# Filler products on TensorE between the two layers of an eight-core graph kernel

### What does this kernel compute?

```python
# layer 0, per batch item: H = 4 heads, Dh = 64, chunks of 256 keys
scores = clip(einsum('bhnd,bhjcd->bhnjc', q, kc) / sqrt(Dh), -10, 10)
scores = where(mask == 0, -10.0, scores)
attn = softmax(scores, axis=-1)                 # within a chunk
ctx = einsum('bhnjc,bhjcd->bhnd', attn, vc)     # summed over chunks
out = layernorm(ctx @ Wo.T + bo + x) * gamma + beta
x = _layernorm(x + out)
# layer 1
h = einsum('bnf,fo->bno', x, W)
s1, s2 = h @ a1, h @ a2
e = leaky_relu(s1[:, :, None] + s2[:, None, :], 0.2) + (1 - adj) * -1e9
out = einsum('bnm,bmo->bno', softmax(e, axis=-1), h)
x = _layernorm(x + out)
```

### What was edited?

A helper `keep_busy(dst, count)` issues `count` products of the 128 x 128 identity (bfloat16) with 512 columns of `limit` into a bank of PSUM that nobody reads before it is started anew. It is called at four places: 20 products behind `spread_first`, 4 behind the last block's `gat_h`, 6 behind `prime(0)`, and 3 behind each of the four shifts of the first two steps. Two waits come with it: one for the reads of the first 12 tiles of `h` (new), and that for all 16 (moved ahead of `spread_none`). Nothing else changes.

```diff
--- before.py
+++ after.py
@@ -1453,6 +1453,11 @@
                     if u == 12:
                         mix_T(n, 0)
 
+            def keep_busy(dst, count):
+
+                for i in range(count):
+                    pe.matmul(dst, lhsT=identb[:, :], rhs=limit[:, 0, blk(0)], start=True, stop=True)
+
             def prime(i):
 
                 if i == 1:
@@ -1579,14 +1584,18 @@
             gat_h(1, (3,))
             gat_h(2)
             spread_first()
+            pe.wait_ge(h_read, (NB - 1) * NT + AHEAD)
+            keep_busy(Sf[:, 0, :], 20)
             for h in range(2):
                 x1T(NB - 1, h)
             gat_h(NB - 1)
+            keep_busy(C[:, 1, :], 4)
             run_transpose(0)
             prime(0)
+            pe.wait_ge(h_read, MT + AHEAD)
+            keep_busy(Sf[:, 0, :], 6)
             spread_none()
             prime(1)
-            pe.wait_ge(h_read, MT + AHEAD)
             for k in range(NB * CH + GLAG):
                 n, j = divmod(k, CH)
                 if n < NB - 1 and j == TRANSPOSE_AT:
@@ -1596,6 +1605,8 @@
                 for h in range(2):
                     if k < NB * CH:
                         shift(k, h)
+                    if k < GLAG:
+                        keep_busy(Sf[:, 0, :], 3)
                     if k >= GLAG:
                         gat_sum(k - GLAG, h)
```

### What did one profiled run look like?

How to read it: one execution, slowest core, us unless ns; L and a number is a source line. 1 busy time by engine, 2 the same in 40 slices (tenths; PEclk the granted TensorE clock), 3 DMA queues, 4 the chain that set the end, 5 groups by cost and what they waited for, 6 DMA issues and landing times.

```text
span 489.9 us, 12324 instructions; the slowest of 8 cores (487.1 to 489.9 us)
## 1 busy us (share of the span) xinstructions
PE 437.5 (89%) x5211; PEld 317.8 (65%) x5211; DVE 401.1 (82%) x712; ACT 317.5 (65%) x405; POOL 350.2 (71%) x299
## 2 busy tenths in 40 slices
PE   4998999999999989999899999888549999999992
PEld 3564766777776757776667767576317776676781
DVE  2546799999989898999999999979888799784734
ACT  2345867868548868659677557455346867969770
POOL 1342869888898899898897898879734465564661
PEclk9999999999999999999999999999667999999998
DMA  6999501560001034112211010000100000100102
GB/s 170 171 133 138 79 2 22 111 88 1 3 2 44 3 44 88 23 27 42 26 21 44 1 46 1 1 28 17 44 0 1 2 1 1 44 1 0 45 1 86
DMA packets 17238, 19.66 MB, mean 40 GB/s; under 512 B 1312, under 2 KB 15648, under 8 KB 17184
## 3 DMA queue, kind: packets, MB, share of 16 engines
q0 software_dynamic: 7488, 8.39, 12.4%
q1 hardware_dynamic: 9696, 10.49, 7.8%
HBM read 23.07 MB, written 2.10 MB: 51 GB/s over the span
## 4 chain that ended last, share of the span: by engine, by line
PE 48%; DVE 27%; ACT 9%; POOL 8%; issue 5%; DMA 1%; POOLq 0%; ACTq 0%; DVEq 0%
PE R L1372 9%; PE S L1341 9%; DVE probs L871 9%; PE S L1295 5%; POOL prest L477 5%; PE R L1295 4%; DVE R L1055 3%; PE S L1491 3%; PE S L1490 3%; PE S L1492 3%; PE R L1368 3%; ACT probs L642 3%; DVE st L907 2%; PE R L1369 2%; PE R L1469 2%
## 5 line engine op out<-in xcount | busy, mean ns | idle before, releaser
L477 POOL TENSOR_TENSOR prest<-probs 128x1024 f16<-128x1024 f32 x96 | 182.7, 1917 | 40.4 <-ACT probs L642 40.0
L642 ACT ACTIVATE probs<-probs,lift 128x1024 f32<-128x1024 f32 x128 | 145.5, 1148 | 80.6 <-DVE probs L871 80.2
L871 DVE SCALAR_TENSOR_TENSOR probs<-S,limit 128x1024 f32<-128x1024 f32 x128 | 151.2, 1213 | 2.1 <-PE S L1341 1.8
L1341 PE MATMUL S<-Q,K 64*128 64x512 f16 x768 | 96.4, 378 | 10.0 <-DVE probs L871 8.8
L1368 PE MATMUL R<-V,probs 128*128 128x65 f16 x768 | 100.7, 194 | 4.1 <-DVE osb L898 1.6
L1368 PEld LDWEIGHTS R<-V,probs 128*128 128x128 bf16 x768 | 83.6, 113 | 29.9 <-issue 18.2
L1369 PE MATMUL R<-V,probs 128*128 128x64 f16 x768 | 100.6, 194 | 0.0
L1370 PE MATMUL R<-V,prest 128*128 128x65 f16 x768 | 99.4, 192 | 0.0
L1372 PE MATMUL R<-V,probs 128*128 128x65 f32 x512 | 89.7, 288 | 0.0
L1372 PEld LDWEIGHTS R<-V,probs 128*128 128x128 f32 x512 | 76.7, 190 | 0.0
L248 POOL TENSOR_TENSOR prest<-probs 128x1024 f16<-128x1024 f32 x24 | 45.4, 1893 | 39.0 <-ACT probs L750 39.0
(11 more groups left out here) (173 smaller groups left out, 768.1 us busy)
## 6 DMA issues: line engine op xcount, KB each, us to landing
limit<-adj POOLq DMA_DIRECT2D x12, 512.0 KB, 12.8
xin<-x SPq DMA_DIRECT2D x5, 512.0 KB, 4.0
Q<-x1t SPq DMA_DIRECT2D x4, 512.0 KB, 2.9
out<-x1t SPq DMA_DIRECT2D x3, 512.0 KB, 3.2
probs<-x SPq DMA_DIRECT2D x2, 512.0 KB, 10.1
Q<-adj POOLq DMA_DIRECT2D x4, 256.0 KB, 4.2
x1t<-x SPq DMA_DIRECT2D x1, 512.0 KB, 8.9
WTh<-adj POOLq DMA_DIRECT2D x2, 256.0 KB, 4.1
```

Source lines behind the costliest of these rows:

```text
L477: pool.tensor_tensor(prest[:, t % SLOTS, :, :], probs[:, t % SLOTS, :, :], pbf[:, t % SLOTS, :, :], ALU.subtract).then_inc(pool_rest_made, 1)
L642: act.activation(probs[:, t % SLOTS, :, :], probs[:, t % SLOTS, :, :], ACT.Exp, scale=1.0 / SC, bias=lift[:, 0:1]).then_inc(exped, 1)
L871: dve.scalar_tensor_tensor(probs[:, t % SLOTS, :, :], S[:, t % 2, :, :], -CLIP, limit[:, tile(t), blk(n)].unsqueeze(1).to_broadcast([P, 2, ...
L1341: last = pe.matmul(S[:, t % 2, e, :], lhsT=K[rows_e, kk, o, m * P:(m + 1) * P], rhs=Q[rows_e, n, qk * FT + o, :], start=(kk, qk) == passes ...
```

### What were the times without the change?

| | |
|---|---|
| time, median of 3 runs | 493.68 us (492.42 to 493.74) |
| the profiled execution: its time / span of its slowest core | 491.72 us / 489.9 us |
| spans of the eight cores | 487.1 to 489.9 us |
| busy in the span | TensorE products 89%, VectorE 82%, GpSimd 71%, ScalarE 65% |
| chain that ended last, by engine | TensorE 48%, VectorE 27%, ScalarE 9%, GpSimd 8% |
| mean granted TensorE clock | 0.971 of full |

### What happened to the run time?

The kernel now needs 0.66% less time.

The kernel with the fillers takes 490.09 us (median of 5 runs, 488.04 to 491.23), beside 493.3 us for the kernel before (5 runs). The ratio is 0.9934, with a 95% interval of 0.9907 to 0.9962: a gain of 0.7%, or 3.2 us. A few executions of the kernel before and of the one without the 20 fillers had a lower granted clock on the four cores of one die (means of 0.84 to 0.93 of full) and took 506 to 529 us; no median or ratio here counts them.

The account below looks back on a forecast made before the run. Between the layers it took half-clock TensorE products as the bound, with VectorE limiting the gains: 1.8 + 0.4 + 1.5 = 3.7 us turned 493.7 into 490.0 us, plus 0.3 us gave 490.3 us, range 488.4 to 492.6 us.

Parts of the forecast that it names:

- h at full clock: Last 24 products of h: 5.11 us on the chain become 2.55 us; VectorE's four maxima then set the end, gaining 1.8 us.
- Short links: From the last maxima to the first shifts: 0.43 against 0.21 us per 512-column product, two or three on the path, gaining 0.4 us.
- First sums: First row of weighted sums, 24 products from 367.9 to 372.9 us: TensorE saves 2.5 us, 1.5 us counted, as sums outrun ScalarE and VectorE.
- The fillers fit the wait: Ahead of the last rows' transposes: 20 fillers of 0.21 us take 4.3 us and fit the 5.49 us gap, costing nothing.
- strongest way to slower: Clock falls during the 20 fillers: 8.6 us instead of 4.3, transposes 3 us late, gains lost, 496.7 us; slower given 0.06.
- 0.3 us for a clock that falls at the shifts: Around the first diagonals the clock may fall again; the 12 fillers then take 0.43 us each, delaying shifts: 0.3 us added.

### Why was the prediction right?

The main cause of the measured gain is TensorE's clock. The fillers keep it at 1.00 where it was 0.50 in the kernel before, in two places: at the last 24 products of h, and at the first weighted sums of layer 1. The fillers are 20 in front of the last rows' transposes, 4 behind the last products of h, 6 behind the first priming product and 12 behind the first four shifts. With all fillers taken out and the two new waits left in, the clock is 0.50 again and the kernel takes 492.99 us, ratio 1.000 to before; with all of them it takes 490.09 us, ratio 0.9934. What the clock gives back arrives only as far as VectorE, the next limit, lets it.

The prediction was 490.3 us with a range of 488.4 to 492.6 us, worked out from 493.7 us (three runs of the kernel before, where five gave 493.3 us); measured were 490.09 us. Point by point:

- **h at full clock, 1.8 us.** The prediction halved 5.11 us of products and let VectorE's four maxima set the end. Measured: the step from the low part of the last rows to the last maximum went from 6.12 to 4.47 us, 1.65 us. The limit it named is the one in the trace: after the change the maxima follow one another without a wait, and only the first tile's 0.84 us of products is on the chain. With the 20 fillers alone this step is 4.46 us, without the 20 it is 6.11 us, so the 20 are what brings it.
- **Short links, 0.4 us.** Measured 0.33 us between the last maximum and the first masked add, and nothing in the next step, where VectorE was already busy nearly all the time. The clock was at 1.00 for part of these links before (0.84 from 355 to 360 us), and only two products on the chain became shorter: the spread, from 0.62 to 0.40 us, and the first shift, from 0.60 to 0.39 us. That is 0.43 us, of which a small operation on VectorE (L1076, 0.16 before and 0.25 us after) takes back 0.09 us. The second priming product is off the chain: ScalarE's 0.70 us (L711) covers it in both kernels. The prediction's "two or three products" was right with two, but the reason it gave, VectorE busy 4.93 of 5 us, is read from 365 to 370 us, behind these links; from 355 to 365 us VectorE was busy 4.24 and 4.20 of 5 us.
- **First sums, 2.5 us less on TensorE of which 1.5 us count.** Measured 1.38 us. The "24 products" at half clock from 367.9 to 372.9 us are 21 sums and a shift on core 7, so 2.5 us stands as a size. VectorE had waited 1.36 us in five pieces for shifts queued behind the slow sums; after the change it waits once, for 0.32 us, and with four waits fewer its operations overlap by 0.36 us more: 1.40 us in all. That engine takes over as the limit, and it caps the gain.
- **The fillers fit the wait.** 20 of them take 4.48 us of a wait of 5.49 us, and 1.18 us of waiting was left (the transposes start at the same distance from the norm in both kernels). With 40 in their place the transposes begin 3.0 us later, VectorE's low part of the last rows 2.24 us later, and most of the gain is gone: 2.46 of 3.38 us along the cores' timelines, 492.01 us and a ratio of 0.9992 (0.9973 to 1.0010) in the time. The "strongest way to slower", fillers of 8.6 us, was thus tried as a length. It named a start 3 us late, which is what was measured, but its 496.7 us counted all of it and the gains as lost; the maxima on VectorE hide 0.75 us, and at a clock that stays at 1.00 the gains at h and in the sums remain. The falling clock itself, which that case assumed, was not seen among the 20.
- **0.3 us for a clock that falls at the shifts.** This addition was not needed in the change: its step from first masked add to first sum is 5.15 us. It was sized rightly, though: with the 12 behind the shifts alone, the clock is 0.50 when they start and that step grows by 0.36 us to 5.53 us.

So the sum of the terms, 1.8 + 0.4 + 1.5 = 3.7 us, stands against 1.65 + 0.33 + 1.38 = 3.4 us along the cores' timelines and 3.2 us in the time. Each term is 0.1 us or so too large, and the 0.3 us added for the shifts, a cost that didn't come, made up for it. So the mechanism was right in the main, and that the total came within 0.2 us is in part luck. What the prediction hadn't seen is that now and then a core would lose the clock in another place, in the short waits around the transposes. It was one core of the 40 in the five executions: core 0 of the profiled execution had 1.37 us of work between 349 and 353 us, the clock fell to 0.50 in it, and its products of h ran slow (5.51 us for the step instead of 4.47 us). As the slowest core makes the time, that execution was the slowest of five. Without the 12 fillers behind the shifts one core lost it in the same place (5.54 us).

What each group of fillers is worth depends on the others. With the 12 behind the shifts alone the cores' way from the last norm to the end is 1.05 us shorter than before, with the 20 alone 2.7 us, with all 3.4 us. Taking the 12 from the full set costs 0.55 us along the timelines, which the times don't resolve (ratios 0.9950 and 0.9934, with overlapping intervals); taking the 20 costs 1.6 us. The 4 and the 6, added to the 20, give 0.14 us. That the 20 alone already shorten the tail by 0.9 us, though the clock falls before the first sums, comes from when it returns: 2.4 us after the first sum (core 7) against 5.0 us before. Why it returns sooner there was not tried and stays open.

The spacing of products of 512 columns is 0.43 us at the 0.50 clock and 0.21 us at 1.00, as the rows of the kernel before show. The Trainium skill, TensorE: Matmul & The Clock Gate, section "Wait — 56ns, not 53.3ns?", gives 426.7 and 215.7 ns for the same; the trace agrees. The Trainium skill, same page, section "What's actually happening", has these as the two levels, 1.2 and 2.4 GHz, and says that the throttled state is the default and activity releases it. In the kernel before, the trace agrees: on core 7 the clock fell to 0.50 at 346 us, within the wait of 5.49 us, and twice returned under products without a pause, at the end of h and 5.0 us into the first sums. But it also fell where TensorE was partly busy: on core 0 of the changed kernel no wait between the 20 fillers and the fall was longer than 1.20 us.

### What carries over to other kernels?

Where TensorE waits for microseconds and then stands at the head of the chain, look at the granted clock of the stretch behind the wait; products that nobody reads, placed in the wait, can win back up to half of the products' time there. Size them to end before the wait does: here 20 were hidden, and 20 more cost 2.24 us. Count the gain only up to the next engine's limit: of 2.5 us saved on TensorE in the first sums 1.4 us arrived, 1.04 us of waits that VectorE lost and 0.36 us of overlap that came with them.

### What did the hardware show unexpectedly?

- Cores that run the same program differ in whether the clock falls: in the same execution of the change, core 7 stays at 1.00 from 340 to 400 us and core 0 drops to 0.50 near 352.5 us, with waits that agree within 0.01 us (1.17, 0.33 and 1.20 us). Without the 20 fillers, the way from the first masked add to the first weighted sum takes 5.15 us on six cores and 5.48 and 5.45 us on two. A placement of fillers that only just suffices holds on most cores, and the slowest core sets the time.
- Fillers at half clock are not harmless: three of them take 1.49 us instead of 0.81 us, and they held a shift up. They also bring the clock back: with the 12 alone it was at 1.00 some 2.5 us ahead of the first sum, although it was 0.50 when they started.
- In the two profiled executions dense work on all eight cores did not lower the clock: from 375 to 380 us every core has 4.83 to 5.00 us of products in 5 us, at 1.00, in both kernels. The Trainium skill, TensorE: Matmul & The Clock Gate, "Seeing it yourself", expects 13/16 of the full clock once three cores of a die run dense matmuls; in these two executions the measurement differs.
